# Probabilities turned by VectorE and DRAM instead of TensorE, and the attended product in two halves

**Trace summary.** How to read it: one execution, slowest core, us unless ns; L and a number is a source line. 1 busy time by engine, 2 the same in 40 slices (tenths; PEclk the granted TensorE clock), 3 DMA queues, 4 the chain that set the end, 5 groups by cost and what they waited for, 6 DMA issues and landing times.

```text
span 465.6 us, 7329 instructions
## 1 busy us (share of the span) xinstructions
PE 449.4 (97%) x2340; PEld 375.6 (81%) x2340; DVE 364.7 (78%) x527; ACT 240.1 (52%) x385; POOL 232.9 (50%) x236
## 2 busy tenths in 40 slices
PE   8999998999999999999999999999999999999991
PEld 7888787788887888788887888878887888888780
DVE  5884797769885897769886798668886798788977
ACT  6664636832478126841468135851469225755541
POOL 2031066321568337681558428681458517653586
PEclk9999999999999999999999999999999999999997
DMA  7999047531042540526033350526024350047013
GB/s 268 349 297 231 10 109 163 181 73 20 2 123 81 132 96 12 178 67 152 0 79 124 107 118 0 158 90 158 1 49 156 98 106 2 23 144 197 1 45 136
DMA packets 58268, 50.44 MB, mean 108 GB/s; under 512 B 23680, under 2 KB 40832, under 8 KB 58240
## 3 DMA queue, kind: packets, MB, share of 16 engines
q1 hardware_dynamic: 58240, 50.09, 38.5%
HBM read 28.58 MB, written 20.97 MB: 106 GB/s over the span
## 4 chain that ended last, share of the span: by engine, by line
PE 76%; DVE 7%; SPq 5%; issue 3%; ACT 3%; DMA 3%; POOL 1%; DVEq 0%; ACTq 0%; POOLq 0%
PE acc L408 26%; PE out_ps L408 25%; PE sc_ps L408 13%; PE pT_ps L529 4%; PE pT_ps L443 2%; SPq L310 2%; DMA r<-w 2%; DMA xf<-xT 1%; PE acc L485 1%; PE acc L486 1%; SPq L314 1%; ACT pT_s L780 1%; DVE pT_s L1053 1%; SPq L282 1%; DVE xf L1202 1%
## 5 line engine op out<-in xcount | busy, mean ns | idle before, releaser
L1319 POOL TENSOR_TENSOR s<-s,rden 128x1024 f32<-128x1024 f32 x28 | 58.1, 2076 | 127.9 <-DVE rden L1048 127.9
L408 PE MATMUL acc<-x_s,w_s 128*128 128x512 f32 x384 | 96.2, 398 | 0.0
L408 PE MATMUL out_ps<-wo_s,act_s 128*128 128x512 f32 x360 | 91.3, 399 | 0.5 <-DVE act_s L982 0.4
L408 PEld LDWEIGHTS acc<-x_s,w_s 128*128 128x128 f32 x384 | 70.4, 188 | 15.4
L408 PEld LDWEIGHTS out_ps<-wo_s,act_s 128*128 128x128 f32 x360 | 65.6, 188 | 14.5 <-issue 0.6
L774 ACT ACTIVATE s<-s 128x1024 f32<-128x1024 f32 x28 | 29.7, 1062 | 75.3 <-DVE s L1037 75.3
L408 PEld LDWEIGHTS sc_ps<-k_bd,q_s 128*128 128x128 f32 x360 | 46.8, 190 | 3.6 <-DVE q_s L982 1.0
L408 PE MATMUL out_ps<-act_s,wq_s 128*128 128x512 f32 x192 | 48.2, 400 | 0.3 <-DVE act_s L992 0.3
L408 PE MATMUL sc_ps<-k_bd,q_s 128*128 128x256 f32 x360 | 48.0, 283 | 0.5 <-DVE q_s L982 0.5
L408 PE MATMUL acc<-act_s,wq_s 128*128 128x512 f32 x192 | 47.9, 398 | 0.0
L1342 POOL TENSOR_TENSOR r<-r,bcast 128x512 f32<-128x512 f32 x28 | 36.5, 1304 | 20.8 <-ACT r L796 20.8
(11 more groups left out here) (166 smaller groups left out, 758.7 us busy)
## 6 DMA issues: line engine op xcount, KB each, us to landing
h_scr<-h_turn SPq DMA_DIRECT2D x32, 256.0 KB, 4.8
r<-h_scr SPq DMA_DIRECT2D x28, 256.0 KB, 2.8
out<-r SPq DMA_DIRECT2D x28, 256.0 KB, 2.0
xf<-xT SPq DMA_DIRECT2D x6, 1024.0 KB, 5.5
xf<-xT SPq DMA_DIRECT2D x8, 256.0 KB, 4.9
cw_b<-cw_scr SPq DMA_DIRECT2D x6, 256.0 KB, 3.9
hf<-w SPq DMA_DIRECT2D x4, 256.0 KB, 3.9
h_turn<-wkT SPq DMA_DIRECT2D x4, 256.0 KB, 5.7
```

Of the source, the lines that this page charges most:

```text
L408: mm = pe.matmul(out_ap, stat(a, k), mov(b, k), start=first and k == ks[0] and j == 0, stop=last and k == ks[-1] and j == 2)
L1319: pool.tensor_tensor(p, p, rden[:, t, :].unsqueeze(2).to_broadcast((P, HEADS, KEYS)), ALU.mult).then_inc(p_norm, PART)
```

**Starting point.**

| what | value |
| --- | --- |
| time, median of 3 runs | 467.27 us (467.14 to 467.99) |
| the profiled execution's own time | 467.71 us |
| its span in the profile | 465.6 us |
| granted TensorE clock | 0.993 |
| PE (TensorE matmul) busy | 449.4 us, 97% |
| PEld (weight load) busy | 375.6 us, 81% |
| DVE (VectorE) busy | 364.7 us, 78% |
| ACT (ScalarE) busy | 240.1 us, 52% |
| POOL (GpSimd) busy | 232.9 us, 50% |
| DMA, share of 16 engines | 38.5%, 50.09 MB |
| chain that ended last | PE 76%, DVE 7%, SPq 5%, issue 3%, ACT 3%, DMA 3%, POOL 1% |

**Computes.**

```python
# layer 0
scores = einsum('bsd,btd->bst', x, ctx);  ti = einsum('bst,btd->bsd', softmax(scores), ctx)
h = tanh(concat([x, ti]) @ W + b) + x
# layer 1
Q, K, V = heads(h @ Wq.T + bq), heads(ctx @ Wk.T + bk), heads(ctx @ Wv.T + bv)
attn = softmax(einsum('bhqd,bhkd->bhqk', Q, K) * scale)
att = merge(einsum('bhqk,bhkd->bhqd', attn, V))
y = h + att @ Wo.T + bo
out = (y - mean(y)) * rsqrt(var(y) + 1e-5) * gamma + beta
```

**Change tried.** In the seven steps of the loop TensorE no longer turns the probabilities. VectorE transposes every 32x32 square of the normalised tile in place; four stores put the turned squares into a scratch tensor in DRAM, one load brings the tile back with keys on the partitions, ScalarE casts it into the high part, and the low part is subtracted in SBUF by GpSimd for tiles 0 to 2 and by VectorE for tile 3. The exponentials' input is written in an order of heads that suits this, and the transposed probabilities lie in pT_s by tile and square. The values' block-diagonal operand is loaded with the keys in halves of 32, in eight transfers instead of four. The attended product runs over two halves of 256 queries, so that the first needs only tiles 0 and 1. The PSUM banks that held the transposes take the scores of tile 2, and the scores of tiles 2 and 3 and those of the next block's tiles 0 and 1 stand earlier in TensorE's order. Each engine's order in a step is laid out anew, and x comes in by four loads of a chunk each. The last block keeps TensorE's transposes, with its columns in the new order.

```diff
+    p_scr = nc.dram_tensor("p_scr", (TILES, P, HEADS * KEYS), F32, kind="Internal").ap()
...
+        pT = pT_s[:, :, :, :].rearrange("p l j n -> p l (j n)").rearrange("p l (t i j b) -> p l t i j b", t=TILES, j=PAIRS, b=SQUARE)
...
+        def by_slot(t):
+
+            return s[:, t % S_BUFS, :].rearrange("p (c k g n) -> p c g k n", c=CHUNKS, k=2, g=GROUP)
+
+        pT7_by_square = pT_ps[:, :].rearrange("p (j i b) -> p i j b", j=PAIRS, b=SQUARE)
...
-        MAX, SUB, SUM, RECIP = 1, 2, 3, 4
+        MAX, SUB = PART // 2, PART
+        SUM, RECIP = PART // 2, PART
...
             def load_v(batch):
-                for a in range(2):
+                src = v_scr[batch, :, :, :].rearrange("p l (c n) -> p (l c) n", c=CHUNKS)
+                for g in range(GROUP):
+                    features = slice(g * HEAD_DIM, (g + 1) * HEAD_DIM)
                     for half in range(2):
-                        col = 2 * HEAD_DIM * a + HEAD_DIM * half
-                        src = v_scr[batch, :, :, :].rearrange("p l (c n) -> p (l c) n", c=CHUNKS)
                         sp.dma_start(
-                            v_bd[half * KEYS:(half + 1) * KEYS, :, :, a, col:col + HEAD_DIM].rearrange("p l c n -> p (l c) n").bitcast(F32),
-                            src[:, :, col:col + HEAD_DIM]).then_inc(v_in, 16)
+                            v_bd[g * SQUARE:(g + 1) * SQUARE, :, :, half, features].rearrange("p l c n -> p (l c) n").bitcast(F32),
+                            src[half * SQUARE:(half + 1) * SQUARE, :, features]).then_inc(v_in, 16)
...
+            def store_probs(st, d, t):
+
+                sp.wait_ge(p_turned, st.at(d, PART * (t + 1)))
+                for i in range(P // SQUARE):
+                    rows_i = slice(i * SQUARE, (i + 1) * SQUARE)
+                    sp.dma_start(p_scr[t, :, :].rearrange("(g k) (i n) -> i k g n", k=SQUARE, i=P // SQUARE)[i],
+                                 s[rows_i, t % S_BUFS, :].rearrange("k (g n) -> k g n", g=GROUP)).then_inc(p_out[t][i], 16)
+
+            def load_probs_T(st, d, t):
+
+                if st.has_prev:
+                    sp.wait_ge(av, st.at(d - 1, PER_BLOCK))
+                for i in range(P // SQUARE):
+                    sp.wait_ge(p_out[t][i], st.at(d, PER_BLOCK))
+                sp.dma_start(pT[:, LO, t, :, :, :].rearrange("p i j b -> p (i j b)").bitcast(F32), p_scr[t, :, :]).then_inc(p_in[t], 16)
+
             def load_rows(st, d, t, dst):
...
+            def load_x_chunk(st, c):
+                if st.has_next2:
+                    sp.wait_ge(h_sum, st.at(1, PART * (c + 1)))
+                    sp.dma_start(xf[:, c, :], xT[c * P:(c + 1) * P, st.rows(2, 0, BLOCK)]).then_inc(x_in[c], 16)
...
+                store_probs(st, 0, 0)
+                load_x_chunk(st, 0)
+                load_probs_T(st, 0, 0)
+                load_x_chunk(st, 1)
                 if new_batch_1:
                     sp.wait_ge(scores, st.at(0, PER_BLOCK))
                     load_k(st.batch(1))
+                store_probs(st, 0, 1)
+                load_probs_T(st, 0, 1)
+                load_x_chunk(st, 2)
+                store_probs(st, 0, 2)
+                store_probs(st, 0, 3)
+                load_probs_T(st, 0, 2)
+                load_probs_T(st, 0, 3)
+                load_x_chunk(st, 3)
+                if st.has_prev:
+                    store(st, -1, 0)
+                load_residual(st, 0)
                 if new_batch_2:
                     sp.wait_ge(l0_proj, st.at(1, PER_BLOCK))
                     load_cw(st.batch(2))
-                if st.has_next2:
-                    sp.wait_ge(h_sum, st.at(1, PER_BLOCK))
-                    load_x(st.rows(2, 0, BLOCK))
-                for pair in ((0, 1), (2, 3)):
-                    if st.has_prev:
-                        for t in pair:
-                            store(st, -1, t)
-                    for t in pair:
-                        load_residual(st, t)
                 if new_batch_1:
                     sp.wait_ge(av, st.at(0, PER_BLOCK))
                     load_v(st.batch(1))
+                if st.has_prev:
+                    store(st, -1, 1)
+                    store(st, -1, 2)
+                load_residual(st, 1)
+                if st.has_prev:
+                    store(st, -1, 3)
+                load_residual(st, 2)
+                load_residual(st, 3)
 
             run_steps(sp, step)
...
             def attn_scores(st, d, t):
+
                 if t == 0:
                     pe.wait_ge(q_lo, st.at(d, PER_BLOCK))
                     pe.wait_ge(k_in, 16 * GROUP * (st.batch(d) + 1))
+                    if d:
+                        pe.wait_ge(att_lo, st.at(0, 2 * PART))
+                elif t == 1:
+                    pe.wait_ge(softmax_step, st.at(d, SUB))
+                elif t == 2:
+                    pe.wait_ge(p0T_copied, st.at(1, PER_BLOCK))
                 else:
-                    pe.wait_ge(softmax_step, st.at(d, PART * (t - 1) + SUB))
-                score_products(st, d, t, sc_banks)
+                    pe.wait_ge(softmax_step, st.at(d, PART + SUB))
+                score_products(st, d, t, pT_banks if t == 2 else sc_banks)
 
             def score_products(st, d, t, banks):
                 for g in range(CHUNKS):
@@ -520,27 +574,29 @@
                                         lambda l, k: k_bd[:, l, g, :], [0], True, True)
                 mm.then_inc(scores, PART)
 
-            def probs_T(st, t):
-                pe.wait_ge(p_norm, st.at(0, PART * (t + 1)))
-
-                if t >= 1:
-                    pe.wait_ge(pT_lo, st.at(0, PART * t))
-                for j in range(PAIRS):
-                    mm = pe.transpose(pT_ps[:, j * P:(j + 1) * P], s[:, t % S_BUFS, j * P:(j + 1) * P], ident[:, :])
-                mm.then_inc(pT_done, PART)
-
-            def attend(st, c):
-                if c == 0:
-                    pe.wait_ge(pT_lo, st.at(0, PER_BLOCK))
-                    pe.wait_ge(v_in, 16 * 4 * (st.batch(0) + 1))
-
-                if c >= 2 or st.last_but_one:
-                    pe.wait_ge(q_lo, st.at(1, PART * (c + 1)))
+            def by_square(ap):
+                return ap.rearrange("p (a b) -> p a b", b=SQUARE)
+
+            def attend(st, half):
+
+                if half == 0:
+                    pe.wait_ge(v_in, 16 * 8 * (st.batch(0) + 1))
+                else:
+                    pe.wait_ge(pT_lo_last, st.at(0, PER_BLOCK))
+                pe.wait_ge(pT_lo, st.at(0, 2 * PART * (half + 1)))
+                tiles = slice(2 * half, 2 * half + 2)
                 banks = att6_ps if st.last_but_one else att_ps
-                for a in range(2):
-                    mm = split_products(banks[c], lambda l, k: v_bd[:, l, c, a, :], lambda l, k: pT_s[:, l, 2 * c + a, :],
-                                        [0], a == 0, a == 1)
-                mm.then_inc(av, PART)
+                for c in range(CHUNKS):
+
+                    if half == 0 and (c >= 2 or st.last_but_one):
+                        pe.wait_ge(q_lo, st.at(1, PART * (c + 1)))
+                    out_ap = by_square(banks[c][:, half * HALF:(half + 1) * HALF])
+                    for a in range(2):
+                        mm = split_products(out_ap, lambda l, k: v_bd[:, l, c, a, :],
+                                            lambda l, k: pT[:, l, tiles, :, 2 * c + a, :].rearrange("p t i b -> p (t i) b"),
+                                            [0], a == 0, a == 1)
+                    if half:
+                        mm.then_inc(av, PART)
 
...
-                probs_T(st, 0)
+                attn_scores(st, 0, 3)
                 layer0_proj(st, 1, 2)
-                attn_scores(st, 0, 3)
-                probs_T(st, 1)
                 layer0_proj(st, 1, 3)
                 if st.has_prev:
                     pe.wait_ge(r_sum, st.at(-1, PER_BLOCK))
-                queries(st, 1, (0, 1), (0, 1))
-                probs_T(st, 2)
-                queries(st, 1, (0, 1), (2, 3))
-                queries(st, 1, (2,), ks)
-                probs_T(st, 3)
-                queries(st, 1, (3,), ks)
+                queries(st, 1, range(CHUNKS), (0, 1))
+                for c in range(CHUNKS):
+                    queries(st, 1, (c,), (2, 3))
                 if st.last_but_one:
                     return
-                for c in range(CHUNKS):
-                    attend(st, c)
+                attend(st, 0)
+                attend(st, 1)
+                attn_scores(st, 1, 0)
                 layer0_scores(st, 2)
                 output(st, 0, ks[:2])
                 layer0_scores_T(st, 2)
                 output(st, 0, ks[2:])
-                attn_scores(st, 1, 0)
+                attn_scores(st, 1, 1)
                 output(st, 1)
-                output(st, 2, ks[:2])
                 layer0_probs_T(st, 2)
-                output(st, 2, ks[2:])
-                attn_scores(st, 1, 1)
+                output(st, 2)
                 output(st, 3)
...
```

(180 more changed lines are left out.)

30 lines of the change are left out of this document (11 added, 19 removed).

**After the run.** New time over old: 1.1049, so slower.

The changed kernel takes 516.27 us (515.54 to 518.83, 4 runs) against 467.63 us before: ratio 1.1049, 95% interval 1.1018 to 1.1081. It is 49 us slower, where 15 us faster was forecast. The profiled execution took 515.54 us, with a span of 513.7 us.

The account below looks back on a forecast made before the run. The prediction took TensorE to bound every middle block: 467.3 us less 22.1 us of transposes gave a floor of 445 us, and 7 us of new waiting made 452 us, range 445 to 464.

Parts of the forecast that it names:

- What TensorE no longer has to do: Seven middle blocks: four groups of eight transposes leave TensorE in each, 0.79 us a group, 22.1 us in all.
- the attended product in halves: Attended product on TensorE: 48 matmuls of 256 columns instead of 24 of 512, 5.7 us either way, nothing added.
- the floor that the prediction worked out: Whole kernel: 467.3 us less the 22.1 us of transposes gives 445 us, before any new waiting.
- Reading the probabilities in strided squares: Attended product: assumed that TensorE reads the strided squares at the same rate, so nothing is added.
- 1 us of new waiting per block, 7 us in all: Seven middle blocks: allowance for new waiting, with nothing allowed for the tail.
- the round trip of the last tile through DRAM: Each block: store 4.8 us and load 2.8 us at half this size, so 8 to 10 us per tile.
- Its whole way: Last tile: softmax, normalising, turning, transfer and splitting take about 20 us, barely fitting about 20 us before the attended product.
- The strongest rival of the prediction: Last tile's DRAM round trip some 5 us late per block: 35 us against 22 saved, 480 us; slower had chance 0.11.

**Why the prediction was wrong.**

**What TensorE no longer has to do: right in the main.** The prediction took 22.1 us of transposes off TensorE, 3.16 us per block, and put nothing on for the attended product in halves. In the kernel without the transfers, a block where the clock stayed at full had TensorE busy for 50.64 us, against 53.05 before: 2.4 us less. Reading the probabilities in strided squares costs nothing to see: twelve matmuls of 256 columns of the attended product take about 1.43 us from start to start at full clock, like the scores. So the floor that the prediction worked out, 467.3 - 22.1 = 445 us, is too low by 5 us at most (7 x 0.75, the difference of 3.16 and 2.41).

**The step that failed: 1 us of new waiting per block, 7 us in all.** The prediction named both the round trip of the last tile through DRAM and its tightness, and then gave it 1 us. A block got 5.5 us longer instead (58.7 against 53.2). It is made up of 6.0 us of idle TensorE, 2.1 us of the same matmuls at a lower clock (52.74 us busy against 50.64), and 50.64 us of work. The last tile's trip from the turn to the cast takes about 10 us in a block, as the prediction's 8 to 10 us had it. Its whole way, from the end of its scores to the end of its low part, took 25.8 us where the prediction had about 20. Had TensorE never waited, it would have needed that tile some 21.3 us after its scores, so the tile was some 4.5 us too late. The prediction also left out what stands behind the transfer: query splits that need no tile, and in the first block a tanh.

**The main cause: transfers on a path with no slack, and engines whose fixed order makes others wait with them.** With the stores and loads of the probabilities and the waits for them left out, and everything else in place, the kernel took 473.7 us (one run) instead of 516.3: 42.6 us hang on the transfers. How much hangs on them depends on the order around them: with ScalarE's and VectorE's query splits put ahead, the kernel took 508.1 us with the transfers and 481.4 without, a difference of 26.7. They act in two ways, and in a third when these are taken away:

- ScalarE stands at the cast of a tile that hasn't landed, and holds query splits that are ready; VectorE holds the last of them until its subtraction for the last tile is done. TensorE waited 2.4 and 3.0 us for them in one block. With the splits put ahead of the casts and the subtraction the kernel took 508.1 us; the wait then went to tile 3 itself (21.1 us in six waits).
- In the first block, 17.3 us longer than before, one queue issues everything. Tile 0's store was issued 10 us after the turn, ScalarE stood 12.0 us at its cast and TensorE 11.7 us behind a tanh that stands after the cast. With the store put first the kernel took 512.9 us (one run), and with the store and the splits put first 499.7.
- The transfers delay other transfers. In the changed kernel this is hidden: ScalarE waited 1.4 us in all for chunks of x. With the store and the splits put first and the loads made but sent to another DRAM tensor, so that no cast waited for one, the kernel still took 494.0 us, against 481.4 with no transfers and the splits put first. ScalarE then waited 17.4 us in all for chunks of x issued behind them.

**The second cause: the chain in SBUF is too long even without transfers.** 473.7 us is still 6 us above the kernel before, and 29 above the floor of 445. A block of it that ran at full clock took 53.2 us, as long as before: 50.6 us of work and 2.6 us of waiting. Before, the transposes kept TensorE at work while the last tile was made ready, and its list of waits has none for the attended product. Now the query product of the last chunk is followed at once by the attended product, while ScalarE has splits and casts to do and VectorE a subtraction that takes 2.5 us beside GpSimd; in 4.1 us at this place ScalarE and GpSimd were busy throughout and VectorE for 3.9. TensorE waited 1.8 us for the query split behind it. With the splits put first, and still no transfers, it waited 2.5 us for the subtraction and the kernel took 481.4 us. So no order of these two steps that was run brings the floor within reach.

**The clock, which the sum held at full.** The granted clock was 1.00 in the blocks before. After TensorE had been busy 3.84 of 9.30 us it was 0.81 in that stretch and 0.74 in the next 6.5 us, a mix of the two levels of 2.4 and 1.2 GHz. In the kernel without transfers a stretch with 2.32 us busy of 4.10 was followed by 1.5 us at 0.91 and then 2 us at 0.50, which is 1.2 GHz. Over the run TensorE's busy time didn't fall at all (448.6 against 449.4 us), though 22 us of work had gone. The Trainium skill's "TensorE: Matmul & The Clock Gate", section "What's actually happening", says that the low clock is the default and that activity lifts it; this trace agrees, as the clock is back at 1.00 in the 13.5 us behind those stretches, in which TensorE was busy throughout.

**The strongest rival of the prediction** had the last tile 5 us late in every block and 480 us. Its mechanism is in the runs: the last tile came some 4.5 us too late in a block. Its price missed the first block (17.3 us longer) and the lower clock, and the query splits held behind the casts. It got a chance of 0.11, though the prediction's own sum had the trip "barely" fit: a path with no slack should have had the larger part.

**What to carry to other kernels.**

Work taken off the bounding engine is won only if the path that replaces it has slack at the place where its result is used; taking 22 us off TensorE here opened gaps of 5 to 7 us in each of the four blocks looked at, whose mean granted clock was 0.94 where it had been 1.00. Where each engine runs in a fixed order, price a new transfer by everything that stands behind the instruction that waits for it, on the waiting engine and on the queue that issues it, and not by its latency alone. The cheap test is to take the transfer out and leave the rest: here it said at once that 42.6 us hung on the transfers and that this order of the engines' work wouldn't have paid without them either.

**What the runs showed of the hardware.**

- VectorE's subtraction of two SBUF operands (128x1024) took from 1.31 to 2.54 us and ended about 1.1 us after the GpSimd operation inside which it had started. In the kernel without transfers, begun at 251.34 while GpSimd's ran from 250.35 to 252.76, it ended at 253.85; with the query splits first, begun at 257.96 while GpSimd's ran until 259.43, it ended at 260.50. Before, with one operand in PSUM, it took 1.21 us with GpSimd's 1.30 us operation running beside it (237.98 and 237.40). The Trainium skill's "SBUF — State Buffer", section "SBUF: two separate sides", says that a VectorE operation with two SBUF inputs and a GpSimd operation that reads SBUF lock each other out of a shared pair of ports: whichever starts first has it for its whole instruction, and the other waits. These times agree. So moving the operand from PSUM to SBUF made the operation up to twice as long at its place in the chain.
- An idle time of 1.84 us was followed by the lower clock in one block of the kernel without transfers, and one of 1.82 us in the next block by none: that block ran at 1.00 throughout. The same gap doesn't cost the same each time.
- The one queue of SyncE took 1.8 to 2.6 us to issue four stores of 128 KB in the changed kernel, and 5.1 to 6.1 us for eight loads of 32 KB. That is 0.4 to 0.8 us for each issue; a quarter of the bytes made it no cheaper.
